# A routed mixture of experts on one core: results loaded group by group behind a computed count, with new unit orders, a fifth tile list and six weight buffers

**Profiler page.** One profiled execution on the slowest core, in us unless ns is written; L12 is line 12 of the kernel. 1 busy time (PEld: TensorE's weight loads), 2 busy tenths in 40 slices (PEclk: granted clock), 3 DMA queues, 4 the chain that ended last, 5 costly groups with the idle time before them and its releaser, 6 DMA issues.

```text
span 239.5 us, 5353 instructions
## 1 busy us (share of the span) xinstructions
PE 180.1 (75%) x1380; PEld 170.0 (71%) x1380; DVE 141.9 (59%) x599; ACT 142.1 (59%) x472; POOL 138.5 (58%) x155
## 2 busy tenths in 40 slices
PE   2616715537999998999998999999999999990000
PEld 1415605536999888998998989999999999980000
DVE  3899579877678787887568333333333333210795
ACT  2876421135667788777597666666666666640790
POOL 4000277777755776777767777777777763542000
PEclk9999999999999999999999999999999999997555
DMA  4799911125114611115521133655111111003995
GB/s 125 233 342 309 249 56 46 57 71 132 55 44 115 145 58 45 48 55 129 130 63 61 46 115 105 163 143 152 47 51 39 41 41 34 28 22 96 342 391 223
DMA packets 29483, 27.82 MB, mean 116 GB/s; under 512 B 5825, under 2 KB 22275, under 8 KB 29454
## 3 DMA queue, kind: packets, MB, share of 16 engines
q1 hardware_dynamic: 24590, 18.82, 28.3%
q0 software_dynamic: 4320, 8.43, 10.4%
q10 hardware_dynamic: 544, 0.22, 0.4%
HBM read 15.94 MB, written 11.97 MB: 117 GB/s over the span
## 4 chain that ended last, share of the span: by engine, by line
PE 60%; DVE 18%; ACT 7%; issue 5%; DMA 4%; SPq 3%; DVEq 0%; POOL 0%; POOLq 0%; ACTq 0%
PE ps L828 27%; PE ps L805 25%; ACT z L445 3%; PE ps L793 3%; DVE X L712 3%; ACT hid L485 3%; PE ps L761 2%; DMA W<-results 2%; DVE vz L588 2%; DMA X<-in_x_dram 2%; DVE zc L577 1%; DVE X L715 1%; PE ps L769 1%; DVE zsum L575 1%; PE ps L751 1%
## 5 line engine op out<-in xcount | busy, mean ns | idle before, releaser
L485 ACT ACTIVATE hid<-ps,w_tile 128x128 f32<-128x128 f32 x284 | 89.3, 373 | 42.5 <-PE ps L805 32.4
L386 POOL DMA_INDIRECT rows<-H,place x64 | 63.8, 998 | 48.7 <-DVE place L633 30.7
L393 POOL DMA_INDIRECT results<-y,tile_in x71 | 71.8, 1012 | 29.2 <-issue 17.4
L805 PE MATMUL ps<-xT,w_tile 128*128 128x128 f32 x568 | 86.0, 284 | 1.8 <-ACT hid L485 1.8
L828 PE MATMUL ps<-W,hid 128*128 x568 | 78.4, 282 | 0.8 <-ACT hid L485 0.6
L805 PEld LDWEIGHTS ps<-xT,w_tile 128*128 128x128 f32 x568 | 75.3, 197 | 3.7 <-ACT hid L485 2.6
L828 PEld LDWEIGHTS ps<-W,hid 128*128 128x128 f32 x568 | 69.8, 194 | 3.5 <-issue 1.7
L692 DVE COPY w_tile<-W 128x516 f32 x71 | 31.6, 447 | 43.5 <-ACT hid L485 41.9
L701 DVE TENSOR_TENSOR y<-ps,W 128x128 f32<-128x128 f32 x71 | 20.3, 286 | 29.3 <-PE ps L828 28.9
L480 ACT ACTIVATE xT<-ps 128x128 f32<-128x128 f32 x71 | 20.1, 283 | 4.1 <-PE ps L793 2.7
L793 PE MATMUL ps<-ident,tile_in 128*128 128x128 f32 x71 | 19.8, 283 | 2.8 <-ACT xT L480 1.4
(11 more groups left out here) (124 smaller groups left out, 142.1 us busy)
## 6 DMA issues: line engine op xcount, KB each, us to landing
tile_in<-rows SPq DMA_DIRECT2D x71, 64.5 KB, 2.6
W<-results SPq DMA_DIRECT2D x16, 256.0 KB, 5.2
X<-in_x_dram SPq DMA_DIRECT2D x8, 256.0 KB, 4.1
W<-in_L_cond_exp_w_dram SPq DMA_DIRECT2D x1, 2048.0 KB, 11.8
W<-in_L_cond_exp_w_dram SPq DMA_DIRECT2D x8, 256.0 KB, 5.0
out_dram<-X SPq DMA_DIRECT2D x8, 256.0 KB, 4.4
results<-y,tile_in POOLq DMA_INDIRECT x71, 2.3
rows<-H,place POOLq DMA_INDIRECT x64, 2.4
```

Source lines behind the costliest of these rows:

```text
L386: pool.indirect_dma_start(out=rows[:, :], out_offset=bass.IndirectOffsetOnAxis(ap=place[:, g, k, i:i + 1], axis=0), in_=H[:, k, g, i, :], ...
L393: pool.indirect_dma_start(out=results[:, :], out_offset=bass.IndirectOffsetOnAxis(ap=tile_in[:, i, D:D + 1].bitcast(i32), axis=0), in_=y[: ...
L485: last = act.activation(hid[:, i % 2, c, :], pHid(i, c), ACT.Relu, bias=w1_tile[:, i % 4, FF + c:FF + c + 1])
L805: last = mm(pHid(i, c), w1_tile[:, i % 4, c * P:(c + 1) * P], xT[:, i % 2, :], start=True, stop=True)
```

**Old kernel.**

| what | before |
|---|---|
| time, median of 3 runs | 238.81 us (238.46 to 241.52) |
| profiled execution: its time, its span | 241.23 us, 239.5 us |
| busy: PE, DVE, ACT, POOL | 180.1, 141.9, 142.1, 138.5 us |
| chain that ended last, by engine | PE 60%, DVE 18%, ACT 7%, issue 5%, DMA 4% |
| GpSimd's result scatters (L393, x71) | first at 83.7 us, last at 216.3 us, median 0.984 us each |
| from such a scatter's issue to landing | 2.1 / 2.3 / 4.4 us (min, median, max) |
| first expert product on the chain (L805) | at 56.3 us |

**Computes.**

```
# x: (128, 32, 128); D = 128, E = 8 experts, FF = 512, TOPK = 2; N = 4096 tokens
h = layernorm(x) * ln_g + ln_b
h_norm = (h - h.mean(1)) * rsqrt(h.var(1) + 1e-8)        # over the 32 tokens of a sample
gamma, beta = split(style_mlp(subj_emb[subject_ids]))    # one pair for each sample
h = h_norm * (softplus(gamma) + 1e-8)[:, None] + beta[:, None]
probs = softmax(h_flat @ router_w)
gates, idx = top_k(probs, 2);  gates = gates / gates.sum(-1)
combine = zeros(N, E).at[n, idx].add(gates)
eout[n, e] = relu(h_flat[n] @ exp_w1[e] + exp_b1[e]) @ exp_w2[e] + exp_b2[e]
out = x + (eout * combine[:, :, None]).sum(1)
```

**Patch.** Each group's results are now loaded as soon as its own last tile's scatter has landed. VectorE computes from the lists, in `last_tiles` (`nd`), how many tiles each group needs (`need_i`); TensorE, at fixed places of its order, waits for the next tile's scatter and counts it in `landed` (`ck`); the sync engine waits for the count. Groups 0 to 5 are loaded first, then groups 0 and 1 stored, then 6 and 7 loaded. The results go into H, the memory of the sent rows, instead of W. In groups 0, 2 and 4 ScalarE scales both experts' results and VectorE only adds. There is a fifth list (after group 6), the tile weights have six places instead of four, two input loads change their order, and the written orders of all engines are new. The orders below are cut to the lines that show what moves.

```diff
--- before.py
+++ after.py
@@ -17,7 +17,7 @@
 ROW = D + 1
 
 
-LISTED = (1, 3, 5, 7)
+LISTED = (1, 3, 5, 6, 7)
 PHASES = len(LISTED)
 TILES_BY = [TOPK * GN * (g + 1) // P - (E - 1) for g in LISTED]
 TILES_BY[-1] += 2 * (E - 1)
@@ -34,50 +34,55 @@
 
 
 PE_ORDER = """
...
-tr7 fa15 tu17 lg6 fb15 sp14 fa16 sp15 fb16 tu18 bk6 fa17 sp16 fb17 tu19 ps6 fa18 tu20 fb18 sp17 fa19 sp18 fb19 tu21 fa20 fb20 sp19
...
-tu48 fa46 fb46 sp45 fa47 tu49 sp46 fb47 tu50 fa48 fb48 sp47 fa49 tu51 sp48 fb49 tu52 fa50 fb50 sp49 fa51 tu53 sp50 fb51 tu54 fa52
...
-sp64 fb65 tu68 fa66 fb66 sp65 fa67 tu69 sp66 fb67 tu70 fa68 fb68 sp67 fa69 sp68 fb69 fa70 fb70 sp69 sp70
...
+bk5 tu10 fa9 fb9 lg5 ck0 tu11 fa10 ck1 fb10 tu12 sp9 ck2 fa11 fb11 ps5 ck3 tu13 sp10 ck4 fa12 fb12 tr6 ck5 tu14 sp11 fa13 fb13
+tu15 sp12 fa14 fb14 tu16 sp13 fa15 fb15 tu17 sp14 fa16 fb16 tu18 sp15 fa17 fb17 tu19 sp16 fa18 fb18 tu20 sp17 fa19 fb19 tu21 sp18
...
+sp44 ck27 fa46 fb46 ck28 tu48 sp45 fa47 ck29 fb47 sp46 ck30 tu49 fa48 fb48 ck31 sp47 tu50 fa49 ck32 fb49 sp48 ck33 tu51 fa50 fb50
...
+tu66 sp63 ck56 fa65 fb65 ck57 tu67 sp64 fa66 ck58 fb66 tu68 sp65 ck59 fa67 fb67 ck60 tu69 sp66 fa68 ck61 fb68 tu70 sp67 ck62 fa69
+fb69 ck63 sp68 fa70 ck64 fb70 sp69 sp70 ck65 ck66 ck67 ck68 ck69 ck70
 """
 ACT_ORDER = """
-hs1 sd0 hs2 sd1 za0 hs3 tb0 za1 so0 sq0 tb1 sd2 sd3 sd4 sx0 sq1 sx1 za2 za3 rw0 rw1 bb0 sq2 sx2 sq3 rw2 sx3 rw3 za4 sq4 sx4 ev0 sd5
...
+hs1 sd0 hs2 sd1 za0 hs3 tb0 za1 sq0 so0 tb1 sx0 bb0 sd2 sd3 sq1 za2 rw0 za3 sx1 sd4 sq2 sd5 rw1 sx2 rw2 sq3 za4 sx3 za5 rw3 ev0
...
 DVE_ORDER = """
-oh0 hs0 st0 st1 rs0 st2 rs1 st3 ce0 st4 gm0 vt0 ce1 mx0 vt1 rs2 rs3 mx1 ch0 ce2 pl0 vt2 ce3 ch1 mx2 pl1 vt3 li0 ch2 mx3 pl2 wc0
-wc1 wc2 wc3 rs4 ch3 ce4 pl3 vt4 st5 mx4 wc4 rs5 li1 yb0 wc5 wc6 yb1 ch4 yb2 wc7 ce5 yb3 wc8 pl4 yb4 wc9 vt5 wc10 yb5 st6 yb6 wc11
...
+oh0 hs0 st0 st1 rs0 rs1 st2 ce0 st3 vt0 gm0 mx0 ce1 rs2 rs3 ch0 vt1 st4 pl0 mx1 ce2 st5 vt2 ch1 mx2 pl1 li0 ce3 ch2 rs4 rs5 vt3
+wc0 pl2 mx3 wc1 wc2 wc3 wc4 ch3 ce4 pl3 li1 yb0 wc5 yb1 wc6 vt4 yb2 wc7 mx4 yb3 wc8 ce5 ch4 yb4 wc9 yb5 wc10 vt5 yb6 wc11 mx5 yb7
...
+wc31 ch7 yb27 wc32 pl7 li4 yb28 wc33 yb29 wc34 yb30 wc35 nd0 yb31 wc36 yb32 wc37 yb33 wc38 ga0 yb34 wc39 gb0 yb35 wc40 yb36 wc41
...
 POOL_ORDER = """
...
-sn28 sn29 sn30 sn31 sn32 sn33 sn34 sn35 sn36 sn37 sn38 sn39 rt0 rt1 rt2 rt3 rt4 sn40 sn41 sn42 sn43 sn44 sn45 sn46 sn47 rt5 rt6
-rt7 rt8 rt9 sn48 sn49 sn50 sn51 sn52 sn53 sn54 sn55 rt10 rt11 rt12 rt13 sn56 sn57 sn58 sn59 sn60 sn61 sn62 sn63 rt14 rt15 rt16
+sn28 sn29 sn30 sn31 rt0 rt1 rt2 rt3 rt4 rt5 sn32 sn33 sn34 sn35 sn36 sn37 sn38 sn39 sn40 sn41 sn42 sn43 sn44 sn45 sn46 sn47 rt6
+rt7 rt8 rt9 rt10 rt11 rt12 sn48 sn49 sn50 sn51 sn52 sn53 sn54 sn55 rt13 rt14 rt15 rt16 sn56 sn57 sn58 sn59 sn60 sn61 sn62 sn63
...
 """
-Y_RING, IN_RING = 24, 16
+Y_RING, IN_RING, W_RING = 24, 16, 6
+
+SCALED_TWICE = (0, 2, 4)
 
 SHARED = 34
 
@@ -201,19 +206,25 @@
         fill_at = sb("fill_at", [1, E], i32)
         tile_i = sb("tile_i", [P, PHASES, 2], i32)
         tile_of = sb("tile_of", [1, 2, SLOTS], i32)
+        to_end = sb("to_end", [1, 2, GROUPS, E])
+        to_end_i = sb("to_end_i", [1, 2, GROUPS, E], i32)
+        within = sb("within", [1, 2, GROUPS, PHASES, E])
+        need = sb("need", [1, GROUPS])
+        need_i = sb("need_i", [1, GROUPS], i32)
 
         ga = sb("ga", [P, 2, GROUPS * GT, E])
         gs = sb("gs", [P, 6, GROUPS * GT])
         gate = sb("gate", [P, TOPK, GROUPS * GT])
 
         tile_in = sb("tile_in", [P, NT, ROW])
-        w1_tile = sb("w1_tile", [P, 4, FF + FC])
+        w1_tile = sb("w1_tile", [P, W_RING, FF + FC])
         xT = sb("xT", [P, 2, P])
         hid = sb("hid", [P, 2, FC, P])
         y = sb("y", [P, Y_RING, D])
 
 
-        back = [W[:, k * N:(k + 1) * N].rearrange("p (g i d) -> p g i d", i=GT, d=D) for k in range(TOPK)]
+        sent_rows = H[:, :, :, :, :].rearrange("p k g i w -> p (k g i w)")
+        back = [sent_rows[:, k * GROUPS * GT * D:(k + 1) * GROUPS * GT * D].rearrange("p (g i d) -> p g i d", i=GT, d=D) for k in range(TOPK)]
         of_expert = W[:, :].rearrange("p (e w) -> p e w", e=E)
 
         ps = ctx.enter_context(nc.psum_tensor("ps", [P, 8, 512], fp32))
@@ -253,6 +264,7 @@
             sem(n) for n in ("var_ready", "sd_ready", "rstd_ready", "z_ready", "zT_ps", "zc_ready", "sq_ready", "vt_ready", "sdt_ready"))
         h_ready, logit_ps, back_ps, rows_ready, m_ready, pos_ps, place_ready, base_ready = (
             sem(n) for n in ("h_ready", "logit_ps", "back_ps", "rows_ready", "m_ready", "pos_ps", "place_ready", "base_ready"))
+        need_ready, landed = sem("need_ready"), sem("landed")
         list_ready, tiles_ready, fill_ready = (sem(n) for n in ("list_ready", "tiles_ready", "fill_ready"))
         b1_ps, b1_sb = sem("b1_ps"), sem("b1_sb")
         gate_d, gate_e, gate_ready = sem("gate_d"), sem("gate_e"), sem("gate_ready")
@@ -291,10 +303,11 @@
             load_x(2)
             sp.dma_start(bD[:, :], column(ln_b)).then_inc(norm_in, 16)
             sp.dma_start(w_router[:, :], router_w).then_inc(router_in, 16)
-            for g in range(3, GROUPS):
+            load_x(3)
+            sp.dma_start(b1raw[:, :], exp_b1.rearrange("e (c p) -> (e c) p", p=P)).then_inc(b1_in, 16)
+            for g in range(4, GROUPS):
                 load_x(g)
             sp.dma_start(of_expert[:, :, 0:FF], exp_w1.rearrange("e d f -> d e f")).then_inc(w1_in, 16)
-            sp.dma_start(b1raw[:, :], exp_b1.rearrange("e (c p) -> (e c) p", p=P)).then_inc(b1_in, 16)
             sp.dma_start(of_expert[:, :, B2_AT:W2_AT], exp_b2.rearrange("(a e) d -> a e d", a=1).to_broadcast([P, E, D])).then_inc(b2_in, 16)
             for e in range(E):
                 sp.dma_start(of_expert[:, e, W2_AT:WIDTH].rearrange("p (c d) -> p c d", c=FC), exp_w2[e].rearrange("(c p) d -> p c d", p=P)).then_inc(w2_in, 16)
@@ -338,14 +351,26 @@
                 for i in range(new.start, new.stop):
                     load(i)
 
-            for n in range(Y_RING):
-                sp.wait_ge(returned[n], 16 * len(range(n, NT, Y_RING)))
-            for g in range(GROUPS):
+            def bring_back(g):
+
+                sp.wait_ge(landed, needed[g])
                 for k in range(TOPK):
                     sp.dma_start(back[k][:, g, :, :], res[k, g]).then_inc(back_in[g], 16)
-            for g in range(GROUPS):
+
+            def store(g):
                 sp.wait_ge(out_ready, g + 1)
                 sp.dma_start(tokens(out, g), X[:, g, :, :]).then_inc(out_done, 16)
+
+            sp.wait_ge(need_ready, 1)
+            needed = [sp.value_load(need_i[0:1, g:g + 1], min_val=1, max_val=NT) for g in range(GROUPS)]
+            for g in range(GROUPS - 2):
+                bring_back(g)
+            for g in range(2):
+                store(g)
+            for g in range(GROUPS - 2, GROUPS):
+                bring_back(g)
+            for g in range(2, GROUPS):
+                store(g)
             sp.wait_ge(out_done, 16 * GROUPS)
 
         @block.gpsimd
@@ -482,7 +507,7 @@
             def relu(i, half):
                 act.wait_ge(hid_ps, 2 * i + 1 + half)
                 for c in (2 * half, 2 * half + 1):
-                    last = act.activation(hid[:, i % 2, c, :], pHid(i, c), ACT.Relu, bias=w1_tile[:, i % 4, FF + c:FF + c + 1])
+                    last = act.activation(hid[:, i % 2, c, :], pHid(i, c), ACT.Relu, bias=w1_tile[:, i % W_RING, FF + c:FF + c + 1])
                 last.then_inc(hid_sb, 1)
 
             def first_relu(i):
@@ -500,8 +525,9 @@
             act.wait_ge(gate_ready, 1)
             for g in range(GROUPS):
                 act.wait_ge(back_in[g], 16 * TOPK)
-                for i in range(GT):
-                    last = act.activation(back[0][:, g, i, :], back[0][:, g, i, :], ACT.Copy, scale=gate[:, 0, GT * g + i:GT * g + i + 1])
+                for k in range(TOPK if g in SCALED_TWICE else 1):
+                    for i in range(GT):
+                        last = act.activation(back[k][:, g, i, :], back[k][:, g, i, :], ACT.Copy, scale=gate[:, k, GT * g + i:GT * g + i + 1])
                 last.then_inc(scaled, 1)
 
         @block.vector
@@ -676,6 +702,27 @@
                 V.tensor_tensor(tile_i[:, p, 0:1], tile_no[:, 0:1], at[:, :], ALU.add)
                 V.tensor_scalar(tile_i[:, p, 1:2], tile_no[:, 1:2], float(WIDTH), None, ALU.mult).then_inc(list_ready, 1)
 
+            def last_tiles(n):
+
+                first = base[0:1, 0:1, 1, :].to_broadcast([1, GROUPS, E])
+                settle(V.tensor_tensor(to_end[:, 0, :, :], base[0:1, 1:GROUPS + 1, 1, :], first, ALU.subtract))
+                settle(V.tensor_scalar(to_end_i[:, 0, :, :], to_end[:, 0, :, :], float(P - 1), None, ALU.add))
+                settle(V.tensor_scalar(to_end_i[:, 1, :, :], to_end_i[:, 0, :, :], P.bit_length() - 1, P.bit_length() - 1,
+                                       ALU.logical_shift_right, ALU.logical_shift_left))
```

(98 more changed lines are left out.)

**Estimate beforehand.** It took the kernel as TensorE's almost idle-free loop of 71 tiles plus a 25 us tail without TensorE work. From 238.8 us it took 6.8 (tail) and 2 (loop), added 1 (counts, list): 231.0 us, 8 in 10 between 226.5 and 235.5.

**After the run.** The edit saved 7.5% of the run time.

| what | before | after |
|---|---|---|
| time | 240.14 us (median of 4 runs beside those of after) | 222.15 us (median of 4; 221.53 to 222.76) |
| ratio | | 0.925, 95% interval 0.917 to 0.934 |
| profiled execution: time, span | 241.23 us, 239.5 us | 222.75 us, 221.0 us |
| first expert product starts | 56.1 us | 52.8 us |
| last matmul of TensorE ends | 215.1 us | 203.7 us |

What follows compares the result with a forecast made beforehand.

Steps and rivals of the forecast that it cites:

- The tail: After TensorE's last tile: groups 0 to 5 already in SBUF, ScalarE starts near 213.9 us, span 6.8 us shorter.
- From ScalarE's first scaling to VectorE's last add: In the tail: scaling starts near 213.9 us, VectorE's last add ends near 230.2 us.
- The loads of groups 6 and 7: In the tail: they wait for group 1's result, near 220 us, and land some 4.4 us later; little loss.
- The loop: TensorE's 71 tiles: even spacing and six weight places save 2 us; added waits, counts and fifth list return about 1.
- an estimated 2 us: Tile loop: even spacing of units and six weight places take back part of the gap between 7.6 and 8.5 passes per us.
- The price of the counts: 71 waits and counts in TensorE's queue, with the fifth list and count on VectorE, cost about 1 us.
- strongest counter-case: TensorE's loop grows about 7 us through scatter waits, cancelling the tail's gain: 239 us; within 2% 0.15, slower by over 2% 0.05.

**Why the prediction was right in direction and wrong in size.**

**The main cause.** The kernel took 222.15 us where 231.0 (226.5 to 235.5) was forecast. The time fell by 18 us because TensorE's loop of 71 tiles ended 11.4 us earlier (215.1 to 203.7 us) and the tail behind it became 7.1 us shorter (24.4 to 17.3 us). The prediction had the second part and missed most of the first. The loop's gain is the new written orders together with the fifth list. The orders (with the two moved input loads) put alone into the kernel before gave 5.8 us (ratio 0.976) and a loop that ended at 209.1 us, since TensorE then stood still for the last list's rows. With the orders, the fifth list and the counts, but four weight places, it ended at 204.5 us. Taking only the fifth list back from the changed kernel cost 5 us and brought the stop (4.4 us) back.

**The tail: right.** Forecast was that groups 0 to 5 lie in SBUF before TensorE ends, that the wait for the last scatter and the first load drops out, and that this is worth 6.8 us of tail. The two spans differ by 7.1 us behind the last matmul, and with the loads at the end again and the counts left out the kernel was 7 us slower, 230.04 us. From ScalarE's first scaling to VectorE's last add 16.3 us were forecast and 16.2 measured (202.3 to 218.5 us). That these agree so well is in part luck, as the path is another: ScalarE and not VectorE sets the pace up to group 4, with 32 scalings in 9.33 us, and it starts them before TensorE's last product is over. The loads of groups 6 and 7, issued in the tail, cost nothing, as forecast.

**The loop: the step that failed.** It is the term "an estimated 2 us" for even spacing and six places, less 1 us for counts and the fifth list: 1 us net for the loop, where 11.4 were measured. The 2 us were not worked out from a row; the forecast held an early pace of 7.6 passes (matmuls of the trace) per us against a late one of 8.5 and counted on part of that gap. (It also let the loop end at 214.3 us; the timeline has 215.1, which the sum doesn't use.) Three things were misread.

- *The late stage was not at its peak.* TensorE was busy for 34.8 of 35 us by the profile, yet two tiles took 3.96 us where the passes need 3.78. (The Trainium skill's page "Perfetto Trace Analysis", in Identifying the Most-Contended Engine, says that matmul busy time isn't a good measure of how near a kernel is to its peak; the trace agrees.) With the new even order, in which the units of every tile follow in one sequence where two had alternated, for the tiles from 34 on, and nothing else, a tile took 1.90 us and the kernel was 3.4 us faster (ratio 0.986, 0.977 to 0.995). One second product in two had waited for its ReLU, for which the order left only about 1 us: its weight loads began 0.24 us after the ReLU's end, as they do where nothing else can hold them, and 0.92 us after it in the even order. The list of waits names none of this.
- *The pace of the early and middle stages was recovered more fully than thought.* From 60 to 150 us TensorE makes 51 passes more than before (19, 20 and 12 in the three stretches of 30 us). With the new orders alone, with four places, it made 269 from 90 to 120 us, as in the changed kernel (249 before), and its first product of the loop started at 52.8 us instead of 56.1. That head start of 3.3 us the prediction did not count at all.
- *The fifth list was booked as a cost.* It was put down as part of 1 us of added work. It is what lets the faster loop run through: the last list's rows wait for group 7's sends (landed at 135.0 us in the kernel with the orders alone) and for eight fills issued one by one until 144.0 us. In the kernel before, TensorE came to that list's first tile only at 150.9 us, too late to notice.

**The six weight places: a part, not the cause.** VectorE's copies of weights waited 38.6 us for ReLUs before and 0.8 us after, the largest change in the list of waits. Six places alone gave 2.1 us (ratio 0.991, 0.986 to 0.996), and four places in the changed kernel cost 1.4 us with overlapping intervals. Where they help most is from 60 to 90 us, 11 passes with the new orders and 25 with the old.

**The price of the counts: of the size forecast.** The prediction allowed 1 us for 71 waits and counts on TensorE together with the list and the count on VectorE, and named as its strongest counter-case 0.1 us for each or scatters that land too late, for 7 us. Without the counts, and with the loads at the end, TensorE's last matmul ended 1.3 us earlier, at 202.5 us, in one trace each, which is no more than two runs of one kernel differ. No wait of TensorE for a scatter shows in the list of waits of after.

**What stays open.** The orders of all engines were changed together; only their late part, the tiles from 34 on, was tried by itself, so which unit's new place speeds up the early and middle stages is not shown. The fifth list was never tried in the old order, where no wait for the last list's rows is seen. How much of the 3.3 us at the start belongs to the moved input loads and how much to the orders wasn't separated. Whether six places are worth more in the old order (2.1 us) than in the new (1.4) is within the noise.

**What to carry to other kernels.**

A busy share of 99% doesn't say that a pipelined engine is at its peak: divide the time of one steady cycle by its passes, and compare with the shortest piece of the same kind (0.89 against 1.06 us here). Look at slack between a producer and its consumer in a written order before adding buffers: here the orders alone gave 5.8 us and two more buffers alone 2.1, though the waits for buffers were the longest in the list. When a loop gets faster, ask which input it will now reach too early; a change that looks like overhead (one more list here) may be what pays for the others.
